# The gate's sigmoid by Exp, Ln, Exp instead of Tanh, with another table of slots, in a graph layer with a Mamba branch

### Which function is being tuned?

```python
h = jnp.maximum(_layernorm(x, axis=-1), 0.0)              # the x of the layer below
# attention over the edges: agg[tgt] += attn * proj[src]
h_local = jax.nn.elu((agg + x.reshape(n, NH, FOUT)).reshape(n, NH * FOUT) + gat_b)
h_local = _layer_norm(h_local, ln_local_g, ln_local_b)
y = _mamba(x[perm], ...)    # in_proj, conv of 4 taps, silu, dt = softplus(...),
                            # h = exp(dt*A)*h + dt*xc*B ; y = h @ C, + xc*D, * silu(z), out_proj
h_attn = _layer_norm(x + y[inv], ln_global_g, ln_global_b)
gate = jax.nn.sigmoid(h_local @ wl.T + h_attn @ wg.T)
h = gate * h_local + (1.0 - gate) * h_attn
ff = jax.nn.relu(h @ ff1_w.T + ff1_b) @ ff2_w.T + ff2_b
return _layer_norm(h + ff, ln2_g, ln2_b)
```

### What does the change do?

The Tanh of the gate (with the factor 0.5 and the added 1 on VectorE) becomes exp(-ln(1 + exp(-x))): three activations for each of the two halves, in place in PSUM, from the table set that is already loaded, so that the two table loads around the Tanh are gone. The step, still named "tanh" in the table, moves within the slot ahead of the softplus steps. The two products on VectorE lose their constants. All tables of slots and the banks are replaced by others, and the gather of X gets one more wait.

```diff
--- before.py
+++ after.py
@@ -899,15 +899,18 @@
 
 
 
-        AT_DVE = dict(st_p=-15, pick0=-6, pick1=-2, yv0=9, yv1=16, rden=11, elu=15, st_l=15, st_a=17, gm=24, st_f=30, hh=24)
-        AT_ACT = dict(ln_p=-15, ap_p=-15, h0T0=-13, h0T1=-13, xcp0=-12, xcp1=-12, z0=-11, z1=-11, silu=-9, rd=-8, sp0=-7, sq0=-7, sp1=-3, sq1=-3, exp=14, ln_l=16, ap_l=16, hLT0=18, hLT1=18, ln_a=18, ap_a=18, hAT0=20, hAT1=20, tanh=23, f0=25, f1=25, f2=26, f3=26, ln_f=30, ap_f=30)
-        AT_POOL = dict(gx=-19, dt0=-5, dt1=-1, ga=9, loc=11, diff=21, xb=22, fg=31, fo=33, out=34, dtx0=-5, dtx1=-1)
-        AT_SP = dict(rd=-6, bc=-3, st0=-4, st1=1)
-        AT_PE = dict(y0=4, y1=8, y2=13, y3=16, D0=2, D1=10)
-        USES = dict(h0T0=(-13, 1), h0T1=(-13, 2), in0=(-12, 0), in1=(-12, 1), in2=(-11, 1), in3=(-11, 2), cv0=(-10,
-                    1), cv1=(-9, 2), dbc=(-8, 2), dt0=(-7, 0), dt1=(-3, 1), hg0=(14, 1), hg1=(14, 2), hLT0=(18, 2),
-                    hLT1=(18, 0), out0=(16, 0), out1=(17, 1), hAT0=(20, 2), hAT1=(20, 0), gate0=(21, 0), gate1=(23,
-                    1), ff1_0=(25, 1), ff1_1=(25, 2), ff1_2=(26, 1), ff1_3=(26, 2), ff2_0=(28, 0), ff2_1=(29, 2))
+        AT_DVE = dict(st_p=-17, pick0=-6, pick1=-3, yv0=8, yv1=16, rden=2, elu=16, st_l=16, st_a=17, gm=24, st_f=30,
+                      hh=24)
+        AT_ACT = dict(ln_p=-16, ap_p=-16, h0T0=-15, h0T1=-14, xcp0=-13, xcp1=-13, z0=-12, z1=-12, silu=-9, rd=-8,
+                      sp0=-8, sq0=-7, sp1=-4, sq1=-4, exp=15, ln_l=16, ap_l=17, hLT0=18, hLT1=18, ln_a=17, ap_a=17,
+                      hAT0=21, hAT1=22, tanh=24, f0=25, f1=26, f2=26, f3=26, ln_f=30, ap_f=30)
+        AT_POOL = dict(gx=-27, dt0=-6, dt1=-3, ga=0, loc=3, diff=22, xb=20, fg=33, fo=33, out=42, dtx0=-6, dtx1=-3)
+        AT_SP = dict(rd=-5, bc=-5, st0=-4, st1=-2)
+        AT_PE = dict(y0=4, y1=8, y2=13, y3=16, D0=1, D1=12)
+        USES = dict(h0T0=(-15, 2), h0T1=(-14, 2), in0=(-13, 2), in1=(-13, 0), in2=(-13, 2), in3=(-12, 2), cv0=(-11,
+                    0), cv1=(-10, 2), dbc=(-8, 2), dt0=(-8, 1), dt1=(-5, 0), hg0=(14, 0), hg1=(15, 2), hLT0=(17, 0),
+                    hLT1=(18, 1), out0=(16, 1), out1=(16, 0), hAT0=(19, 1), hAT1=(21, 1), gate0=(23, 1), gate1=(23,
+                    0), ff1_0=(25, 0), ff1_1=(25, 2), ff1_2=(25, 0), ff1_3=(26, 2), ff2_0=(28, 2), ff2_1=(29, 1))
         uses = sorted(USES, key=lambda what: USES[what][0] % NG)
         home = {what: PSW[USES[what][1]] for what in USES}
 
@@ -920,7 +923,7 @@
             (AT_ACT["xcp0"], "carry in0"), (AT_ACT["xcp1"], "in1"), (AT_ACT["z0"], "in2"), (AT_ACT["z1"], "in3"),
             (AT_ACT["hLT0"], "hLT0"), (AT_ACT["hLT1"], "hLT1"), (AT_ACT["hAT0"], "hAT0"), (AT_ACT["hAT1"], "hAT1"),
             (AT_ACT["silu"], "silu0 silu1 siluz"), (AT_ACT["rd"], "rd"),
-            (AT_ACT["sp0"], "over0 under0 E0"), (AT_ACT["sq0"], "L0 m0 s0"), (AT_ACT["tanh"], "g0 g1"),
+            (AT_ACT["sp0"], "over0 under0 E0"), (AT_ACT["sq0"], "L0 m0 s0"), (AT_ACT["tanh"], "gE0 gE1 gL0 gL1 g0 g1"),
             (AT_ACT["f0"], "f0"), (AT_ACT["f1"], "f1"), (AT_ACT["f2"], "f2"), (AT_ACT["f3"], "f3"),
             (AT_ACT["sp1"], "over1 under1 E1"), (AT_ACT["sq1"], "L1 m1 s1"),
         ])
@@ -1163,6 +1166,7 @@
                 at = AT_POOL["gx"]
                 if due(at, s, on):
                     cc, mm = c - at // NG, m - at // NG
+                    a_dve.wait(pool, cc - 1, "st_p")
                     a_pool.wait(pool, cc - 3, "xb")
                     alone(pool)
                     a_pool.done(nc.gpsimd.tensor_copy(idx[:, mm % 3, :].rearrange("p (s o) -> p s o", o=1),
@@ -1344,6 +1348,21 @@
                     a_act.wait(act, cc, "in3")
                     a_act.done(nc.scalar.activation(XS[:, mm % 2, 2:4, :], XS[:, mm % 2, 2:4, :], ACT.Silu), "siluz")
                     nc.scalar.preload_act_table_set("natural_log_exp_and_others")
+                at = AT_ACT["tanh"]
+                if due(at, s, on):
+                    cc = c - at // NG
+                    for h in range(HALVES):
+                        w = home[f"gate{h}"][:, :]
+                        a_pe.wait(act, cc, f"gate{h}")
+                        a_act.done(nc.scalar.activation(w, w, ACT.Exp, scale=-1.0), f"gE{h}")
+                    for h in range(HALVES):
+                        w = home[f"gate{h}"][:, :]
+                        a_act.wait(act, cc, f"gE{h}")
+                        a_act.done(nc.scalar.activation(w, w, ACT.Ln, bias=1.0), f"gL{h}")
+                    for h in range(HALVES):
+                        w = home[f"gate{h}"][:, :]
+                        a_act.wait(act, cc, f"gL{h}")
+                        a_act.done(nc.scalar.activation(w, w, ACT.Exp, scale=-1.0), f"g{h}")
                 at = AT_ACT["rd"]
                 if due(at, s, on):
                     cc = c - at // NG
@@ -1358,15 +1377,6 @@
                 at = AT_ACT["sq0"]
                 if due(at, s, on):
                     softplus_log(c - at // NG, 0)
-                at = AT_ACT["tanh"]
-                if due(at, s, on):
-                    cc = c - at // NG
-                    nc.scalar.preload_act_table_set("silu_and_others")
-                    for h in range(HALVES):
-                        w = home[f"gate{h}"][:, :]
-                        a_pe.wait(act, cc, f"gate{h}")
-                        a_act.done(nc.scalar.activation(w, w, ACT.Tanh, scale=0.5), f"g{h}")
-                    nc.scalar.preload_act_table_set("natural_log_exp_and_others")
                 for k in range(FF // P):
                     at = AT_ACT[f"f{k}"]
                     if due(at, s, on):
@@ -1612,14 +1622,14 @@
                         w = home[f"gate{h}"][:, :]
                         a_act.wait(dve, cc, f"g{h}")
                         a_pool.wait(dve, cc, "diff")
-                        a_dve.done(nc.vector.scalar_tensor_tensor(w, w, 1.0, DIFF[:, h, :], ALU.add, ALU.mult), f"gm{h}")
+                        a_dve.done(nc.vector.tensor_tensor(w, w, DIFF[:, h, :], ALU.mult), f"gm{h}")
                 at = AT_DVE["hh"]
                 if due(at, s, on):
                     cc = c - at // NG
                     for h in range(HALVES):
                         a_dve.wait(dve, cc, f"gm{h}")
-                        a_dve.done(nc.vector.scalar_tensor_tensor(HAT[:, h, :], home[f"gate{h}"][:, :], 0.5, HAT[:, h, :],
-                                                                  ALU.mult, ALU.add), f"h{h}")
+                        a_dve.done(nc.vector.tensor_tensor(HAT[:, h, :], home[f"gate{h}"][:, :], HAT[:, h, :],
+                                                         ALU.add), f"h{h}")
                 for h in range(HALVES):
                     at = AT_DVE[f"pick{h}"]
                     if due(at, s, on):
```

### What does the profiler show before the change?

One profiled execution on the slowest core, in us unless ns is written; L12 is line 12 of the kernel. 1 busy time (PEld: TensorE's weight loads), 2 busy tenths in 40 slices (PEclk: granted clock), 3 DMA queues, 4 the chain that ended last, 5 costly groups with the idle time before them and its releaser, 6 DMA issues.

```text
span 9854.0 us, 126409 instructions
## 1 busy us (share of the span) xinstructions
PE 7476.4 (76%) x26004; PEld 3817.5 (39%) x26004; DVE 8143.2 (83%) x13369; ACT 6231.1 (63%) x11880; POOL 6881.5 (70%) x4252
## 2 busy tenths in 40 slices
PE   7732587777777877787778777887788778877876
PEld 5611243433343333343333333333334333433333
DVE  8897688888888888888888888888888888888886
ACT  3500566666666666666666666666666666666665
POOL 5533577777777777777777777777777777777775
PEclk8755788888888888888888888888888888888888
DMA  7222444444454444444444454445444544444443
GB/s 274 60 25 25 116 133 139 140 138 135 135 140 136 137 135 139 138 137 132 140 138 138 130 142 137 137 130 143 136 139 131 141 138 139 131 139 139 139 135 89
DMA packets 674961, 1292.35 MB, mean 131 GB/s; under 512 B 97886, under 2 KB 112243, under 8 KB 674064
## 3 DMA queue, kind: packets, MB, share of 16 engines
q1 hardware_dynamic: 584296, 1086.78, 38.7%
q0 software_dynamic: 79968, 193.14, 7.5%
q10 hardware_dynamic: 9800, 2.99, 0.1%
HBM read 1057.38 MB, written 225.79 MB: 130 GB/s over the span
## 4 chain that ended last, share of the span: by engine, by line
PE 45%; DVE 19%; issue 14%; ACT 10%; DVEq 1%; ACTq 0%; POOL 0%; DMA 0%; SPq 0%; POOLq 0%
DVE HS L1552 8%; PE PSW L1478 7%; PE PSW L1505 7%; PE PSW L1511 7%; PE PSW L1447 5%; DVE GS L1562 3%; PE PSW L1454 3%; PE PSW L1457 3%; ACT PSA L1233 2%; PE PSY L1400 2%; PE PSW L1463 2%; PE PSW L1499 2%; PE PSW L1469 2%; PE PSW L1472 2%; DVE st_f L1536 1%
## 5 line engine op out<-in xcount | busy, mean ns | idle before, releaser
L1089 POOL TENSOR_TENSOR DB<-DXR,BB 128x1024 f32<-128x1024 f32 x1568 | 3681.3, 2363 | 1367.2 <-DMA DXR<-dx_rows 707.9
L1552 DVE TENSOR_TENSOR_SCAN HS<-PSA,last_h,DB 128x512 f32<-128x512 f32 x3136 | 3863.2, 1278 | 366.7 <-ACT PSA L1233 158.5
L1233 ACT ACTIVATE PSA<-DTR,a_rep 128x512 f32<-128x512 f32 x3136 | 2101.4, 691 | 1303.8 <-DVE HS L1552 1294.9
L1562 DVE TENSOR_TENSOR GS<-HS,CC 128x1024 f32<-128x1024 f32 x1568 | 1907.5, 1217 | 0.6
L1447 PE MATMUL PSW<-out_w,YV 128*128 128x256 f32 x1568 | 544.3, 508 | 472.7 <-DVE YV L1570 472.7
L1478 PE MATMUL PSW<-HAT,ff_w 128*128 128x512 f32 x1568 | 867.9, 706 | 15.6 <-ACT F L1376 8.4
L1400 PE MATMUL PSY<-GS,sel_y 128*32 128x512 f32 x6272 | 791.4, 613 | 57.2 <-issue 44.0
L1505 PE MATMUL PSW<-H0T,in_w 128*128 128x512 f32 x1568 | 725.5, 605 | 2.1 <-ACT XCP L1312 1.5
L1493 PE MATMUL PSW<-ff_w,F 128*128 128x256 f32 x3136 | 709.3, 379 | 0.0
L1511 PE MATMUL PSW<-XCP,conv_d 128*128 128x512 f32 x1568 | 689.3, 592 | 0.0
L1463 PE MATMUL PSW<-ident,LV 128*128 128x128 f32 x784 | 168.0, 353 | 654.4 <-ACT RS L1286 654.4
(11 more groups left out here) (220 smaller groups left out, 14225.8 us busy)
## 6 DMA issues: line engine op xcount, KB each, us to landing
DTR<-dt_rows SPq DMA_DIRECT2D x1568, 256.0 KB, 3.4
DXR<-dx_rows SPq DMA_DIRECT2D x1568, 256.0 KB, 3.9
agg_table<-zeros SPq DMA_DIRECT2D x98, 520.0 KB, 8.8
dt_rows<-DT SPq DMA_DIRECT2D x196, 256.0 KB, 2.0
dx_rows<-DTX SPq DMA_DIRECT2D x196, 256.0 KB, 2.3
BB<-bc_rows SPq DMA_DIRECT2D x196, 256.0 KB, 4.6
CC<-bc_rows SPq DMA_DIRECT2D x196, 256.0 KB, 5.5
X<-in_x,idx POOLq DMA_INDIRECT x392, 6.2
```

The costliest lines, as they stand in the source:

```text
L1089: c_pool.done(nc.gpsimd.tensor_tensor(DB[:, db_at(m1, s1), :, :], DXR[:, s1 % LDR, :].unsqueeze(1).broadcast_to([P, QN, CH]), BB[:, m1 % 2 ...
L1233: c_act.done(nc.scalar.activation(PSA[:, q, :], DTR[:, s1 % LDR, :], ACT.Exp, scale=a_rep[:, q, group(s1):group(s1) + 1]), f"a{q}_{s1}")
L1552: c_dve.done(nc.vector.tensor_tensor_scan(HS[:, q, :], PSA[:, q, :], DB[:, db_at(m, s), q, :], last_h[:, group(s), q:q + 1], ALU.mult, ALU ...
L1562: c_dve.done(nc.vector.tensor_tensor(GS[:, gs_at(m, s), :, :], HS[:, :, :], CC[:, m % 2, :, :], ALU.mult), f"g{s}")
```

### How long did it take before?

| | before |
|---|---|
| median time | 9862.44 us |
| profiled execution | 9855.91 us, span 9854.0 us |
| VectorE (DVE) | 8143.2 us busy, 83% |
| TensorE (PE) | 7476.4 us busy, 76% |
| GpSimd (POOL) | 6881.5 us busy, 70% |
| ScalarE (ACT) | 6231.1 us busy, 63% |
| chain that ended last | PE 45%, DVE 19%, issue 14%, ACT 10% |

### What was predicted before the run?

VectorE, about 84% busy, was taken to bound the main part. Gains of 0.7 (gate), 2.5 (ELU) and 0.5 us (smaller waits) make 3.7 per chunk; two thirds, 2.5 by 98 chunks, is 245 us: 9620 us, range 9380 to 9880.

### What happened to the run time?

Change in run time: -4.7%.

| | before | after |
|---|---|---|
| median time | 9864.14 us (4 runs) | 9403.32 us (4 runs, 9396.64 to 9419.15) |
| ratio | | 0.9534, 95% interval 0.9517 to 0.9550 |
| span of the profiled execution | 9854.0 us | 9417.2 us |

What follows compares the result with a forecast made beforehand.

Steps and rivals of the forecast that it cites:

- The formula saves nothing: Gate's sigmoid on ScalarE: removes loads and Tanh worth 3.7 us per chunk, adds four Exp and two Ln, 4.0 us.
- The wait for the gate: VectorE before the gate's product: 5.1 + 1.4 + 1.4 - 2.8 - 0.7 = 4.4 us per chunk, a gain of 0.7.
- The wait for the convolution on ScalarE: ScalarE's wait of 2.8 us per chunk before the Silu should go, as the convolution stands a slot earlier.
- The sum: The forecast's addition for VectorE's gate wait: longer chain 1.4, decays ahead 1.4, convolution -2.8, VectorE product -0.7, from 5.1 to 4.4 us.
- The waits around the ELU: VectorE before the ELU: most of the 3.0 us wait goes, say 2.5 us per chunk, and about 0.5 of smaller waits.
- the two moves that the prediction put behind the gain: Second pick of dt now in slot 13, ELU in slot 16 (its exponential in 15), so hg is filled earlier; 2.5 us.
- Two thirds of the waits: Of 3.7 us of VectorE waits per chunk, 2.5 us counted as gain, 245 us over 98 chunks.
- The way to the other side: Longer gate chain and crowded slots 0 and 8 delay feed-forward; convolution's wait stays; net 1 us per chunk, 9960 us; slower 0.20.

### Why was the prediction right, and where its steps were not?

The prediction said faster, 9620 us with a range of 9380 to 9880; measured were 9403 us, and 9864 before. That lies 23 us above the lower end of the range: the gain of 245 us that was forecast is about half of the 461 us measured. The main cause of the gain is the new table of slots as a whole; the sigmoid's formula has no part in it. With the formula taken out again and the new table kept, the kernel took 9377.5 us; with the formula alone and the old table 9868.6 us, 1.0005 of before.

Some names for what follows. YV is VectorE's product that closes the scan of a half chunk, from TensorE's sum over the states; TensorE's out products take it next, and the statistics of the attention branch are made of them. hg is what the ELU works on, summed by TensorE in two PSUM banks. The pick of dt is the VectorE step that ends a softplus and frees its bank. rden is the reciprocal of the attention's denominators. All waits are per chunk, 67 chunks from 3000 to 9000 us before and 71 after.

**The formula saves nothing: right for the kernel's time, too low for ScalarE's work.** It removes two table loads and two Tanh, 3.7 us per chunk, and adds six activations. The prediction took the six for 4.0 us; they took 3.2, so ScalarE has 0.6 us less to do. In the old table VectorE waited 0.7 us longer for the gate with it, and the waits behind it fell by about as much.

**The wait for the gate, predicted to fall from 5.1 to 4.4 us: the term was mis-sized.** It fell to 0.3 us, and 2.4 us stand before YV, which now fills the place just ahead of it: 2.7 us together. The wait for the convolution on ScalarE did go, as forecast (187.5 us to 0.9). Two terms account for the difference. The sum took the chain up to the first gate half for 3.3 us, and it took 2.5. And it took for granted that VectorE comes to the gate as early as before; in after 0.9 us of another wait, for DB (GpSimd's input of the scan), stands ahead of it in slot 8. The sum also let YV fill 0.7 us of the gap; YV waits itself, for TensorE's sum, which comes right behind the gate's products. The gate's own wait is short because YV's covers it: in one chunk YV started at 5076.97 us and ended at 5077.66, and the gate's product still waited for ScalarE until 5077.90, so without YV in its way VectorE would have stood there for 2.2 us. The parts of slots 2 to 8 together show that none of this is gain there: 36.74 us before and 36.76 after, with 1.8 us more work for rden, most of it one instruction that became slow (below), and 0.6 us for YV in it. Both steps came out of slots 9 to 14, which fell by 0.7 us.

**The waits around the ELU, predicted to give 2.5 us and 0.5 of smaller ones: right in place, wrong on what turns them into time.** The stretch of slots 15, 0 and 1 fell by 4.07 us of the 4.74 per chunk, and its waits from 4.99 to 1.11. The ELU's own wait of 3.0 us went altogether. A second one went that the prediction did not name, 1.1 us for TensorE's out products (77.0 us over 67, in after none). YV stands in slot 0; with the ELU in slot 15 it comes after the ELU and one more scan, with the ELU in slot 16 ahead of it. TensorE's wait for YV, before and after:

```profile
PE PSW L1447 <- DVE YV L1570: 329.2, 68, 5.1
PE PSW L1457 <- DVE YV L1580: 31.0, 36, 1.8
```

It was 4.6 to 4.9 us in all five kernels measured with the ELU in slot 15, and 0 to 2.4 us in all six with the ELU in slot 16, whatever else they changed.

But the two moves that the prediction put behind the gain, the pick in slot 13 and the ELU in slot 16, did not bring it. With the ELU one slot later alone the kernel took 9797 us, 0.7 us less per chunk for a wait of 3.0 us removed; with the pick earlier alone 10014 us; with both 10021 us. Each wait taken away uncovered one for another engine: behind the ELU's wait stood the gather of X on GpSimd, ahead of the DB of slot 0 (2.5 us of waiting per chunk with the ELU moved, 5.7 with pick and ELU), and behind the pick's wait stood the last norm's output, which frees the second bank of hg.

**Two thirds of the waits, for other waits will take their place: right in kind, too low in size.** The prediction counted 2.5 of 3.7 us; even the full 3.7 would have been short of the 4.7 measured. VectorE's idle time fell by 6.2 us per chunk (13.4 to 7.2), and 1.4 us more work came in, nearly all of it one slow instruction (below). That is 4.7 us by 98 chunks, 465 us.

**The way to the other side** was a net loss of 1 us per chunk, 9960 us, with a longer gate chain and the convolution's wait in place; its text speaks of 2.1 us more lost than won, and does not say how that becomes 1. The change did not go that way. Such a time was reached by other means: half of the table is enough. With the new slots 9 to 15 and the old 0 to 8 the kernel took 10002 us, with the new 0 to 8 and the old 9 to 15 9874.8 us (1.0005), with both 9403 us. So the gain does not lie in either half but in their fitting together. In after the gather of X stands in slot 5, out of the way of slot 0, and the statistics of X in slot 15, where VectorE has something to do until DB is there. GpSimd, then VectorE:

```profile
5027.98 4.68 POOL L1092 TENSOR_TENSOR DB<-DXR,BB 128x1024 f32<-128x1024 f32 x2 [3.26 <-DVE last_h L1566]
```

```profile
5028.86 1.40 DVE L1546 BATCH_NORM_STATS2 st_p<-X 128x6 f32<-128x256 f32 x4
5030.41 0.38 DVE L1551 BATCH_NORM_AGGREGATE mv_p<-st_p 128x2 f32<-128x6 f32 x4 [0.15 <-DVE st_p L1546]
5030.88 2.47 DVE L1562 TENSOR_TENSOR_SCAN HS<-PSA,last_h,DB 128x512 f32<-128x512 f32 x2
```

DB of slots 0 and 1 starts at 5027.98, just after the scans of slot 15 have ended, and the scan of slot 0 waits for nothing. In 62 of 71 chunks that scan did not wait for DB; in the other nine it waited up to 3.8 us, which makes 0.4 us on average. These two moves were in the kernel with the new slots 0 to 8, and the ELU's and the pick's in the other, which would explain why neither half pays.

**What stays open.** That it is these two moves that the second half lacked is read from the traces and argued; no run moved them alone together with pick and ELU. The wait that the gather of X got is part of the new table in all these kernels and was not tried apart. Nor is it shown what the remaining entries of the table are worth. That these two halves must go together is shown.

### What carries over to other kernels?

In a kernel whose engines run fixed rows of steps against each other, the wait that a profile puts before an instruction is not what removing it brings: here 3.0 us of wait before the ELU gave 0.7 us when the ELU was moved alone, and 4.7 us were gained only when the steps of VectorE, TensorE, ScalarE and GpSimd around it moved together. Before pricing such a move, look at the same moment on every other engine and ask which of them would end the wait next, and how much later. And take a bundle apart by halves both ways: a half of the table that costs 1.5% alone and one that is worth nothing alone made 4.7% together.

### What did the runs show of the hardware?

**A small VectorE instruction ten times as long beside a busy GpSimd.** The first step of rden, a TENSOR_SCALAR of 128x16, took 165 ns on average before, where GpSimd stood waiting for it, and 1686 ns after. Of after, GpSimd's timeline and then VectorE's:

```profile
5044.97 4.66 POOL L1092 TENSOR_TENSOR DB<-DXR,BB 128x1024 f32<-128x1024 f32 x2
```

```profile
5047.95 1.71 DVE L1587 TENSOR_SCALAR rden<-AG 128x16 f32<-128x16 f32 x1
```

It ends at 5049.66, when GpSimd's pair of products ends (5049.63); in 69 of 71 chunks it took more than 0.4 us and ended within 0.04 us of GpSimd's product. The same instruction took 164 ns in the kernel with slots 9 to 15 and the gather of AG old, and 1117 ns on average, up to 2.4 us, in the kernel with these new and all else old. The Trainium skill, page "SBUF — State Buffer", section "Who interferes with whom", has it that a VectorE tensor_scalar in a two-port mode and a GpSimd instruction take a shared port pair exclusively, and that the later one blocks until the other is done. The trace agrees: the end is that of GpSimd's instruction, and the length is the time to it; in which mode the instruction ran the trace does not show.

**TensorE at half clock right after a wait.** Two stretches of the kernel before, behind a wait of 5.06 us for YV: eight out products, then the next eight (columns: the stretch, its length, busy time of PE, PEld, DVE, ACT and POOL, granted clock, DMA share, GB/s).

```profile
5067.90:5071.70 3.80, 3.78 (x9) 3.07 (x10) 3.77 (x5) 3.60 (x8) 3.80 (x2) 0.50 0.80 266
5072.70:5074.60 1.90, 1.90 (x10) 1.67 (x9) 0.57 (x6) 1.06 (x5) 1.90 (x2) 1.00 0.57 142
```

The same products took 3.78 us at a granted clock of 0.50 (1.2 GHz) and 1.89 us at 1.00 (2.4 GHz). This wait of TensorE thus costs its own length and some 1.9 us of slow work behind it. In after TensorE hardly waits here (0.4 us per chunk), and the mean of an out product fell from 508 to 386 ns.

**Table loads without anything around them.** Each load took 1283 ns, and ScalarE was idle for at most 1.2 us in all before the 67 loads of one line. The next instruction started as the load ended, in the kernel before:

```profile
5022.43 1.28 ACT L1369 ACT_TABLE_LOAD   x1
5023.72 1.30 ACT L1233 ACTIVATE PSA<-DTR,a_rep 128x512 f32<-128x512 f32 x2
```

The Trainium skill, page "ScalarE: Activation LUTs", section "What ACT_TABLE_LOAD costs", gives the same 1283 ns and adds about 1380 ns of drain for each switch. The 1283 ns agree; no drain shows here, so by the trace a load is worth half of that sum in this kernel.
